# Four passes of 512 tokens in place of five, the first begun on 256, with four blocks' first products on 128

### What is the reference?

```python
def layernorm(x):
    m = mean(x); v = mean((x - m) ** 2)
    return (x - m) / sqrt(v + 1e-5)

def s5(u):                      # 32 complex states, scanned over the sequence
    xs = associative_scan(a=Lam_bar, b=u @ B_bar.T)
    return 2 * real(xs @ C.T) + D * u

def ffn(x):                     # weights are 8-bit integers
    W = lambda wq, s: (wq - 128) * s[:, None]
    h = silu(x @ W(gate).T) * (x @ W(up).T)
    return h @ W(down).T

x = x + layernorm(s5(layernorm(x)))
x = x + layernorm(ffn(layernorm(x)))
```

### What does the change do?

There are four passes of 512 tokens. The first begins on its first 256 tokens with blocks 0 to 21, takes all 512 from block 22 to 43, and then runs blocks 0 to 21 again for its last 256 tokens: 66 slots in all. The S5 layer of tiles 2 and 3 is worked beside the first slots, that of the second pass beside slots 20 to 50. The S5 layer of the second pass is now transposed by DMA. The rings of weights have places that differ by stretch (`places`). In the lead, the gate and up products of blocks 0 to 3 on the first tile's 128 tokens come as soon as that tile is transposed: four products ahead of the second tile's transposes and four behind them. The slots of those blocks then do the other 128 tokens. The last column group of the last pass takes two tiles together, then the third and the fourth alone. The core of the diff:

```diff
...
-PASS = (256, 512, 512, 512, 256)
-NP = len(PASS)
-NO = tuple(n // 128 for n in PASS)
-OT = tuple(sum(NO[:i]) for i in range(NP))
+NP = 4
+PT = 4
+NTOK = 128 * PT
 BLK = 256
-RING = tuple(4 if n == 256 else 2 for n in PASS)
-FRONT = ((0, 1, 2, 3), (0, 1, 2, 3, 5, 6, 9, 10),
-         (0, 1, 3, 4, 6, 7, 10, 11), (0, 1, 3, 4, 6, 7, 10, 11),
-         (0, 1, 3, 4))
-BUS = ((5, 7), (5, 7, 10, 14), (6, 9, 12, 16), (6, 9, 12, 16), (6, 9))
-BACK = ((11, 15), (11, 15, 19, 23), (12, 16, 20, 24), (12, 16, 20, 24),
-        (12, 16))
-LASTSLOT = (24, 32, 34, 34, 26)
+GN = (2, 2, 4, 4, 4)
+NG = len(GN)
+GO = tuple(sum(GN[:i]) for i in range(NG))
+BESIDE = (None, 0, 0, 1, 2)
+LEAD = GN[0]
+ENTER = 22
+NS = (HB + ENTER, HB, HB, HB)
+S0 = tuple(sum(NS[:i]) for i in range(NP))
+FRONT = (None, (0, 1, 2, 3), (20, 21, 23, 24, 26, 27, 30, 31),
+         (5, 6, 8, 9, 11, 12, 15, 16), (5, 6, 8, 9, 11, 12, 15, 16))
+BUS = (None, (5, 7), (26, 29, 32, 35), (11, 14, 17, 21), (11, 14, 17, 21))
+BACK = (None, (11, 13), (33, 36, 39, 42), (18, 21, 25, 29),
+        (18, 21, 25, 29))
 QD = 2
-OFF = (0, 5, 5, 6)
-WD0_ISSUE = ((25, 29, 33, 37), (30, 33, 37, 40), (30, 33, 37, 40),
-             (31, 34, 37, 40), ())
-WD0_CONV = ((30, 34, 38, 42), (34, 37, 41, 44), (34, 37, 41, 44),
-            (35, 38, 41, 44), ())
-DGS = ((0, 1, 2, 3),) * 4 + ((3, 0, 1, 2),)
+WD0_ISSUE = ((44, 47, 51, 55), (30, 33, 37, 40), (30, 33, 37, 40), ())
+WD0_CONV = ((50, 54, 58, 62), (34, 37, 41, 44), (34, 37, 41, 44), ())
+DGS = ((0, 1, 2, 3),) * 3 + ((3, 0, 1, 2),)
 L4_ROOT = 1
-L4_APPLY = ((2, 3, 5, 6),) * 4 + ((2, 4, 11, 13),)
+L4_APPLY = (2, 3, 5, 6)
+WG_AT = (185, 193, 165, 173, 90, 60, 68)
+WU_AT = (189, 197, 169, 177, 181, 64, 72)
+def slot(p, i):
+    if p:
+        return i, 0, NTOK
+    if i < ENTER:
+        return i, 0, 256
+    if i < HB:
+        return i, 0, NTOK
+    return i - HB, 256, NTOK
+def hb_done(p, hb):
+    return S0[p] + hb + 1 + (HB if p == 0 and hb < ENTER else 0)
+def places():
+    gate, up = [], []
+    for n in range(S0[-1] + NS[-1]):
+        if n < ENTER:
+            gate.append(n % 5)
+            up.append(n % 5)
+        elif n < ENTER + 2:
+            gate.append(2 + n - ENTER)
+            up.append(2 + n - ENTER)
+        elif n < HB:
+            gate.append((4, 0, 1)[(n - ENTER - 2) % 3])
+            up.append(n % 2)
+        elif n < NS[0]:
+            gate.append((5, 6, 1, 4, 0)[(n - HB) % 5])
+            up.append((5, 6, 0, 1)[(n - HB) % 4])
+        else:
+            gate.append((1, 4, 0)[(n - NS[0]) % 3])
+            up.append((0, 1)[(n - NS[0]) % 2])
+    return gate, up
+SPLIT = 4
...
     def ffn_bank(p, m):
+        if p == 0 and m < 2 * SPLIT:
+            return ps[m % 4][:, (m // 4) * 256:(m // 4) * 256 + 256]
+        if p == 0:
+            return ps[(m + 1) % 3]
         return ps[(0, 1, 2)[m % 3] + (0 if p % 2 == 0 else 4)]
...
     def xt_bank(k, h):
-        return psb[2 * k + h]
+        return psb[h] if k == 0 else psb[6 + h]
...
+        def asked_at(at, n):
+            before = slot_before(at, n)
+            if before is None:
+                return n - 5 if n < HB else n - 3
+            return before
...
+        for n in range(5):
+            gate_weights(n)
+            up_weights(n)
         g.dma_start(drep[:, :], d_in["drep"]).then_inc(d_rep_in, 16)
+        total = S0[-1] + NS[-1]
         for p in range(NP):
-            for hb in range(HB):
-                if hb + RING[p] < HB:
-                    g.wait_ge(g_mm, p * HB + hb + 1)
-                    gate_weights(p, hb + RING[p])
-                    g.wait_ge(u_mm, p * HB + hb + 1)
-                    up_weights(p, hb + RING[p])
...
         for qu in range(4):
             y_quarter(0, 1, qu)
+        def first_tile_product(m):
+            hb = m // 2
+            if m % 2 == 0:
+                t.wait_ge(wg_in[hb], 16)
+            else:
+                t.wait_ge(wu_in[hb], 16)
+            w = wgb[hb] if m % 2 == 0 else wub[hb]
+            for kt in range(16):
+                t.matmul(ffn_bank(0, m)[:, 0:128],
+                         w[:, kt * 128:(kt + 1) * 128],
+                         xnt[0][:, kt * NTOK:kt * NTOK + 128],
+                         start=(kt == 0), stop=(kt == 15))
         t.wait_ge(x1_ok, 1)
         lead_transposes_x(0)
+        wait_evac(t, tj["x", 0], 0)
+        wait_evac(t, tj["x", 0], 1)
+        for m in range(4):
+            first_tile_product(m)
+        t.wait_ge(x1_ok, 2)
         lead_transposes_x(1)
+        for m in range(4, 2 * SPLIT):
+            first_tile_product(m)
         for p in range(NP):
-            n_tok = PASS[p]
-            if p < QD:
-                wait_evac(t, jobs_through(p) - 1, 0)
-                wait_evac(t, jobs_through(p) - 1, 1)
+            if p == 0:
+                wait_evac(t, tj["x", LEAD - 1], 0)
+                wait_evac(t, tj["x", LEAD - 1], 1)
             else:
-                t.wait_ge(xnt_in, xnt_count(OT[p] + NO[p] - 1))
-            for hb in range(HB):
-                n = p * HB + hb
-                b, use = wuse[p, hb]
-                t.wait_ge(wg_in[b], 16 * use)
-                if hb == 0 and p >= 1:
-                    t.wait_ge(e_st, s2n(p - 1, 2, NO[p - 1] - 1))
+                t.wait_ge(xnt_in, xnt_count(PT * p + PT - 1))
+            for i in range(NS[p]):
+                n = S0[p] + i
+                hb, c0, c1 = slot(p, i)
+                gb, ub = gate_at[n], up_at[n]
+                if p == 0 and i == ENTER:
+                    wait_evac(t, tj["x", PT - 1], 0)
+                    wait_evac(t, tj["x", PT - 1], 1)
+                t.wait_ge(wg_in[gb], 16 * uses_of(gate_at, n))
+                if i == 0 and p >= 1:
+                    t.wait_ge(e_st, s2n(p - 1, 2, PT - 1))
+                d0 = 128 if n < SPLIT else 0
                 if n >= 2:
                     t.wait_ge(h_ok, n - 1)
                 for kt in range(16):
-                    mm = t.matmul(ffn_bank(p, 2 * hb)[:, 0:n_tok],
-                                  wgb[b][:, kt * 128:(kt + 1) * 128],
-                                  xnt[p % 2][:, kt * n_tok:(kt + 1) * n_tok],
+                    mm = t.matmul(ffn_bank(p, 2 * i)[:, d0:c1 - c0],
+                                  wgb[gb][:, kt * 128:(kt + 1) * 128],
+                                  xnt[p % 2][:, kt * NTOK + c0 + d0:
+                                             kt * NTOK + c1],
                                   start=(kt == 0), stop=(kt == 15))
                     if kt == 15:
                         mm.then_inc(g_mm, 1)
-                if p + 1 < NP:
-                    insert(p + 1, hb - OFF[p], 0)
-                t.wait_ge(wu_in[b], 16 * use)
+                for q in range(1, NG):
+                    if BESIDE[q] == p:
+                        insert(q, i, 0)
+                t.wait_ge(wu_in[ub], 16 * uses_of(up_at, n))
                 if n >= 1:
                     t.wait_ge(silu_ok, n)
                 for kt in range(16):
-                    mm = t.matmul(ffn_bank(p, 2 * hb + 1)[:, 0:n_tok],
-                                  wub[b][:, kt * 128:(kt + 1) * 128],
-                                  xnt[p % 2][:, kt * n_tok:(kt + 1) * n_tok],
+                    mm = t.matmul(ffn_bank(p, 2 * i + 1)[:, d0:c1 - c0],
+                                  wub[ub][:, kt * 128:(kt + 1) * 128],
+                                  xnt[p % 2][:, kt * NTOK + c0 + d0:
+                                             kt * NTOK + c1],
                                   start=(kt == 0), stop=(kt == 15))
                     if kt == 15:
                         mm.then_inc(u_mm, 1)
-                if p + 1 < NP:
-                    insert(p + 1, hb - OFF[p], 1)
...
-        t.wait_ge(e_st, s2n(p, 1, 1))
-        for ti in range(2):
+        t.wait_ge(e_st, s2n(p, 1, PT - 1))
+        for tiles in ((0, 1), (2,), (3,)):
             for hb in range(HB):
                 r, o = hb // 11, hb % 11
-                if o == 0:
+                if o == 0 and tiles[0] == 0:
                     t.wait_ge(wdz, 4 * (wdn(p, 3) - 1) + r + 1)
-                mm = t.matmul(s2_bank_ap(p, 3, ti),
-                              Hbuf[:, hb * PASS[p] + ti * 128:
-                                   hb * PASS[p] + (ti + 1) * 128],
-                              wdp[r][:, o * 512:(o + 1) * 512],
-                              start=(hb == 0), stop=(hb == HB - 1))
-                if hb == HB - 1:
-                    mm.then_inc(s2_done, 1)
+                for ti in tiles:
+                    mm = t.matmul(s2_bank_ap(p, 3, ti),
+                                  Hbuf[:, hb * NTOK + ti * 128:
+                                       hb * NTOK + (ti + 1) * 128],
+                                  wdp[r][:, o * 512:(o + 1) * 512],
+                                  start=(hb == 0), stop=(hb == HB - 1))
+                    if hb == HB - 1:
+                        mm.then_inc(s2_done, 1)
...
-        for c in range(4):
```

(213 more changed lines are left out.)

255 lines of the change are left out of this document (117 added, 138 removed).

### What did one profiled run look like?

The page is one execution under the profiler, slowest core; times in us unless marked ns, Lnnn a source line. Parts: engine busy times, 40 slices in busy tenths (PEclk is TensorE's granted clock), DMA queues, the critical chain, the costliest instruction groups (busy, mean ns, idle before and its releaser), DMA issues.

```text
span 1991.0 us, 27772 instructions; the slowest of 8 cores (1969.7 to 1991.0 us)
## 1 busy us (share of the span) xinstructions
PE 1914.7 (96%) x10544; PEld 1026.9 (52%) x10544; DVE 696.0 (35%) x1034; ACT 305.0 (15%) x361; POOL 430.3 (22%) x716
## 2 busy tenths in 40 slices
PE   3899999999999999999999999999999999999997
PEld 2788744444444444444444444444444444488853
DVE  6667232444441222344453122332241122232124
ACT  4534100221110000222111000022010000021101
POOL 6345210231321100123222100023121110033300
PEclk9899999999999999999999999999999999999999
DMA  9789986885677432798569544286467544299955
GB/s 282 260 274 349 360 303 218 243 225 181 183 262 246 159 145 88 263 257 209 167 213 293 193 157 163 80 323 189 139 207 258 197 159 145 88 334 411 304 200 200
DMA packets 150368, 444.37 MB, mean 223 GB/s; under 512 B 72672, under 2 KB 72672, under 8 KB 130400
## 3 DMA queue, kind: packets, MB, share of 16 engines
q0 software_dynamic: 74736, 341.87, 50.4%
q1 hardware_dynamic: 75504, 100.73, 17.4%
HBM read 224.71 MB, written 33.55 MB: 130 GB/s over the span
## 4 chain that ended last, share of the span: by engine, by line
PE 88%; DMA 6%; DVE 3%; issue 2%; ACT 1%; POOL 0%; DVEq 0%; ACTq 0%; POOLq 0%; SPq 0%
PE ps L1194 30%; PE ps L1152 28%; PE ps L1164 28%; DMA arena<-wg 3%; DMA arena<-wu 2%; PE ps L1029 1%; DVE arena L1296 1%; PE ps L1064 1%; PE ps L1211 1%; DMA arena<-u 0%; DVE arena L1370 0%; PE ps L976 0%; DMA arena<-wd 0%; DVE arena L1450 0%; DVE arena L1463 0%
## 5 line engine op out<-in xcount | busy, mean ns | idle before, releaser
L1152 PE MATMUL ps<-arena 128*128 128x512 bf16 (+1 forms) x3520 | 651.5, 339 | 13.6 <-DMA arena<-wg 12.3
L1164 PE MATMUL ps<-arena 128*128 128x512 bf16 (+1 forms) x3520 | 649.5, 338 | 7.0 <-DMA arena<-wu 6.7
L1194 PE MATMUL ps<-arena 128*128 128x512 bf16 x2728 | 589.6, 379 | 0.0
L1152 PEld LDWEIGHTS ps<-arena 128*128 128x128 bf16 x3520 | 345.7, 98 | 284.7 <-issue 22.2
L1164 PEld LDWEIGHTS ps<-arena 128*128 128x128 bf16 x3520 | 344.4, 98 | 275.6 <-issue 14.5
L1194 PEld LDWEIGHTS ps<-arena 128*128 128x128 bf16 x2728 | 267.0, 98 | 321.4
L1502 DVE SCALAR_TENSOR_TENSOR arena<-ps,arena 128x512 bf16<-128x512 f32 (+1 forms) x220 | 141.5, 643 | 731.9 <-PE ps L1164 730.2
L947 ACT ACTIVATE arena<-ps,arena 128x512 bf16<-128x512 f32 (+1 forms) x220 | 132.3, 601 | 1510.9 <-PE ps L1152 1510.7
L645 POOL DMA_DIRECT2D arena<-wg x220 | 124.4, 565 | 600.4 <-PE ps L1152 508.2
L1511 DVE TENSOR_SCALAR arena<-arena 128x5632 bf16<-128x5632 bf16 x76 | 123.8, 1629 | 316.9 <-DMA arena<-wd 316.8
L650 POOL DMA_DIRECT2D arena<-wu x220 | 124.3, 565 | 473.4 <-PE ps L1164 468.5
(11 more groups left out here) (135 smaller groups left out, 491.7 us busy)
## 6 DMA issues: line engine op xcount, KB each, us to landing
arena<-wg POOLq DMA_DIRECT2D x220, 512.0 KB, 5.1
arena<-wu POOLq DMA_DIRECT2D x220, 512.0 KB, 4.8
arena<-wd POOLq DMA_DIRECT2D x76, 1408.0 KB, 6.0
arena<-uprev SPq DMA_DIRECT2D x16, 1024.0 KB, 9.5
arena<-u SPq DMA_DIRECT2D x16, 1024.0 KB, 12.6
x1sp<-arena SPq DMA_DIRECT2D x16, 1024.0 KB, 5.8
arena<-x1sp SPq DMA_DIRECT2D x16, 1024.0 KB, 9.3
out<-arena SPq DMA_DIRECT2D x14, 1024.0 KB, 6.7
```

Of the source, the lines that this page charges most:

```text
L1152: mm = t.matmul(ffn_bank(p, 2 * hb)[:, 0:n_tok], wgb[b][:, kt * 128:(kt + 1) * 128], xnt[p % 2][:, kt * n_tok:(kt + 1) * n_tok], start=(kt ...
L1164: mm = t.matmul(ffn_bank(p, 2 * hb + 1)[:, 0:n_tok], wub[b][:, kt * 128:(kt + 1) * 128], xnt[p % 2][:, kt * n_tok:(kt + 1) * n_tok], start ...
L1194: mm = t.matmul(s2_bank_ap(p, dg, ti), Hbuf[:, hb * n_tok + ti * 128: hb * n_tok + (ti + 1) * 128], wdp[r][:, o * 512:(o + 1) * 512], star ...
```

### What were the times without the change?

| what | value |
|---|---|
| time, median of 3 runs | 1989.45 us (1989.13 to 1990.62) |
| span of the profiled execution | 1991.0 us (cores 1969.7 to 1991.0 us) |
| TensorE matmul busy | 1914.7 us (96%) |
| VectorE, ScalarE, GpSimd busy | 696.0, 305.0, 430.3 us |
| chain that ended last, by engine | PE 88%, DMA 6%, DVE 3%, issue 2%, ACT 1% |
| gate, up matmuls of 512 columns | 2112 each, 480.7 and 480.3 us busy |
| gate, up matmuls of 256 columns | 1408 each, 170.9 and 169.2 us busy |
| loads of gate, up and down weights | 220, 220 and 76 |

### What was predicted before the run?

The prediction took TensorE, busy for 96% of the span, to bound the kernel; gains of 5.4, 4 and 3 us less charges of 3 and 2 us made about 7.5 us, so 1982 us, range 1970 to 1996 us.

### What happened to the run time?

Run time went up by 1.5%.

The changed kernel is slower. Its median is 2021.0 us (2009.77 to 2033.24 us) against 1990.03 us of the kernel before, a ratio of 1.0151 with a 95% interval of 1.0121 to 1.0181. In two of its four executions cores 2 and 3 ran at a lower granted clock (0.97 in the mean, and 0.81 from 80 to 240 us in the profiled one, for a reason that no run shows) and set times of 2030.7 and 2033.2 us, while the other two took 2009.8 and 2011.3 us, so what is explained here is the 20 us (1.0103) of these two, on core 1, which kept its clock.

The account below looks back on a forecast made before the run.

Parts of the forecast that it names:

- I charge 3 us there: 22 slots on 256 tokens behind slot 43, with first down group loads: a 3 us loss, judged by an earlier DMA-saturated stretch.
- The gain of 5.4 us for giving six transposes to DMA: Second pass's S5 tiles beside the first pass: six of twelve TensorE transposes, 0.89 us each, go to DMA, saving about 5.4 us.
- The prediction's way to the slower side: S5 steps crowded into 22 short slots, then saturated DMA behind slot 43, stall TensorE 20 us: about 1997 us; slower, chance 0.18.
- the forecast 4: Lead: eight early 128-token products, worth about 7 us, hold the second tile's transposes back some 3 us; 4 us gained.
- the forecast 3: Long passes with the four-tile S5 layer beside them lose 9.7 us of 331; a third gate buffer may save 3 us.
- The entry at slot 22: Tight entry of tiles 2 and 3 at slot 22, charged as a 2 us loss.
- the three gains of the forecast: Six transposes given to DMA 5.4 us, early products in the lead 4 us, third gate buffer in the long passes 3 us.

### Why was the prediction wrong?

**The main cause.** The prediction said 1982 us; the two shorter executions of the changed kernel took 2010 us. The change lets DMA transpose the second pass's tiles, and the third of these four transposes falls into the 22 short slots of 256 tokens behind slot 43, beside the first down pieces. These slots need nearly all that the DMA engines carry: two blocks of 524 kB in each slot of 3.5 us are 300 GB/s, and the four down pieces of 1.44 MB add some 75 GB/s over the stretch (an estimate from the sizes and starts in the trace). While the transpose was under way the engines were busy for a share of 1.19 and moved 256 GB/s; with plain copies of the same bytes, which leave the data untransposed, they moved 414 GB/s. With the skip product earlier in both, the copies took the ratio to the kernel before from 1.0038 to 0.9945, which is 18.5 us (14 us by the mean times). With the transposes kept and half of the gate and up bytes left out in those slots it went to 0.9951. Either side of the overlap taken away gives back about the same.

**The step that failed: "I charge 3 us there".** The prediction saw the saturated DMA of the first pass before the change (353 GB/s at a share of 1.01, TensorE idle for 4.9 us of 100) and took that stretch as comparable. It was not: in it TensorE did the transposes, and 892 packets of 8051 were under 512 B; the new stretch has 5318 of 11844. TensorE stood still there in one wait of 16.4 to 26.8 us on every core. The gain of 5.4 us for giving six transposes to DMA was booked without what they cost where they land. The prediction's way to the slower side, 20 us of stalls and 1997 us, named this stretch, but it also blamed the first 22 short slots, crowded with S5 steps, which did not stall for more than 1.0 us at a time on any core, and it was priced too low.

The Trainium skill, "DMA: Bandwidth & Descriptors", section "Queues, rings and completion order", says that each DMA engine takes turns, packet by packet, between the queue rows that have work. That agrees with a transpose of many small packets in one queue landing after 33.9 us beside large weight packets in the other, against a median of 5.8 us, and after 13.1 us when the gate and up packets were half as large; no run here shows the turns themselves.

**A cost that was not in the sum.** The tables put the second pass's output products three slots apart instead of four, and the skip product on GpSimd (4.0 us) then starts one slot ahead of its use. TensorE waited twice for the sum with that product, 9.4 us in all, and ran at its lower clock behind each wait, 1.6 and 2.7 us more (granted clock 0.56 in the product behind the longer one). Starting that product one slot earlier gave back 13 us. Behind the long wait for the SiLU a 256-token product took 3.4 us from start to start, at a granted clock of 0.50, and 1.75 us else. The Trainium skill, "TensorE: Matmul & The Clock Gate", section "Part 1: The HAM clock gate (the 'warmup' mystery)", names 1.2 and 2.4 GHz as the two states and the lower as that after idle time; the trace agrees, with these two times.

**What held.** Six TensorE transposes of 0.89 us went away (96 records in place of 192), as forecast 5.4 us. The early products gained 3.0 us on core 1 and 3.9 us on core 3 against the forecast 4, and without them the fifth slot came 3.5 us later. With the third gate buffer the waits for gate weights are gone (7.1 us on core 1 before, none after), but the waits for up weights went from 11.1 to 12.3 us. In the long pass with four tiles beside it TensorE was idle for 2.8 to 10.8 us of 331 on the eight cores before, 6.5 us in the mean, and for 2.2 to 6.5 us of 325 after, 4.3 us in the mean: 2 us against the forecast 3, and on core 1 it grew from 5.1 to 6.4 us. The entry at slot 22 cost 0.2 us, not 2. With the skip product earlier and plain copies for the transposes the kernel stood 0.55%, 11 us, below the one before, where the three gains of the forecast (5.4, 4 and 3) sum to 12.4. That these lie so close is partly luck: 9.2 to 11.6 us of standstill were left in that run, and a gain came in that the forecast did not have, the short waits for the S5 sums, 5.8 us on core 1 before and 0.8 us there.

**A theory that fell on the way.** The trace names ScalarE, held by a buffer that a transpose still reads. A second buffer for that tile removed this wait and not the time: 19.8 to 30.4 us of waits for up weights took its place, ratio 1.0126. The down pieces have a part in the slow transpose: asked for later, they left the third tile's transpose to land after 8.6 to 11.2 us in place of 27.4 to 37.7, but the fourth, now beside them, took 23.1 to 35.4 us, and the time did not fall (1.0101). Asking for them ahead of the short slots was not tried.

### What carries over to other kernels?

Before work is moved from an engine to DMA, look at the stretch in which it will land, and compare it with a stretch of before that has the same kinds of transfers: nearly the same share of busy time stood for 256 GB/s here (1.19) and for 414 GB/s (1.12). A wait for an engine that itself waits names the messenger; ask what that engine's own release was short of, look at what happened to the next transfer in line, and test by taking away either side of an overlap. When steps are put closer together, check each engine's lead time: one slot too few for a product of 4 us cost 13 us.

### What was not expected of the hardware?

A DMA transpose of a 128x2048 bf16 tile, 5.8 us in the median, took 33.9 us on core 1 beside block loads and down pieces (27.4 to 37.7 us on the eight cores), and 8.6 to 11.2 us where the down pieces came later. The loads lost as well: 256 GB/s at a share of 1.19 against 414 GB/s at 1.12 with plain copies. Whether the small packets, the transposing itself or the turns between the queues take the engines' time was not separated and stays open.
